# Causal attention: another table of places for the maxima of the next batch

### Which function is being tuned?

```python
x = x + _L0_attn_ref(_layernorm(x), Wq, bq, Wk, bk, Wv, bv, Wo, bo)   # 16 heads of 8
# in _L0_attn_ref:
scores = jnp.einsum('bhqd,bhkd->bhqk', q, k) / math.sqrt(D) + bias     # a slope of each head times |i - j|
scores = jnp.where(causal, scores, -jnp.inf)
probs = jax.nn.softmax(scores, axis=-1)
out = jnp.einsum('bhqk,bhkd->bhqd', probs, v) ...  @ Wo.T + bo
x = x + _L0_ffn_ref(_layernorm(x), ...)      # experts
x = x + _L1_attn_ref(_layernorm(x), ...)     # cosine attention
x = x + _L1_ffn_ref(x, ...)                  # slots
```

### Which lines change?

Two units in place of three stand ahead of the last products of the batch before, and the number of units at each of the three places of heads 0 to 12 is read from a table. The units and their order stay as they were, and so do all other items. The units ahead now also stand in the step that has no scores, where no other item parts them from those that follow.

```diff
-MAX_HEADS = range(0, 13)
-MAX_BEFORE = 3
+MAX_BEFORE = 2
+MAX_AT = ((3, 0, 3), (2, 0, 1), (1, 0, 0), (0, 2, 0), (0, 2, 2), (2, 2, 0), (1, 1, 0), (1, 2, 1), (1, 2, 2), (0, 0, 2),
+          (0, 2, 0), (0, 1, 1), (1, 2, 2))
...
-    slots = [(h, step) for h in MAX_HEADS for step in range(3)]
     work, taken = [], 0
 
-    if front and back:
+    if front:
         taken = MAX_BEFORE
         work += [("max", u) for u in range(taken)]
...
-            if front and (h, n) in slots:
-                upto = (slots.index((h, n)) + 1) * len(MAX_UNITS) // len(slots)
-                work += [("max", u) for u in range(taken, upto)]
-                taken = max(taken, upto)
+            if front and h < len(MAX_AT):
+                work += [("max", u) for u in range(taken, taken + MAX_AT[h][n])]
+                taken += MAX_AT[h][n]
```

### What does the profiler show before the change?

One profiled execution on the slowest core, in us unless ns is written; L12 is line 12 of the kernel. 1 busy time (PEld: TensorE's weight loads), 2 busy tenths in 40 slices (PEclk: granted clock), 3 DMA queues, 4 the chain that ended last, 5 costly groups with the idle time before them and its releaser, 6 DMA issues. The chain is left out here.

```text
span 4470.5 us, 71143 instructions
## 1 busy us (share of the span) xinstructions
PE 3979.3 (89%) x24296; PEld 2398.9 (54%) x24408; DVE 3145.9 (70%) x4707; ACT 2259.9 (51%) x3512; POOL 1978.9 (44%) x1469
## 2 busy tenths in 40 slices
PE   4888888867996799999999999999994999789999
PEld 1544444546995333333333333333333888679998
DVE  4666666653222577777777777777767999789998
ACT  1554555566663455555555555555552333245554
POOL 1000000026402755555555555555413999744444
PEclk9999999989997799999999999999997999899999
DMA  3222222142322000000000000000002000000000
GB/s 75 31 32 33 32 32 32 31 147 71 109 76 65 8 6 6 5 6 5 5 5 5 5 6 6 6 5 5 1 1 66 0 0 0 10 16 8 8 8 9
DMA packets 87457, 108.77 MB, mean 24 GB/s; under 512 B 14529, under 2 KB 59585, under 8 KB 86593
## 3 DMA queue, kind: packets, MB, share of 16 engines
q1 hardware_dynamic: 78994, 88.34, 8.5%
q0 software_dynamic: 8192, 16.79, 1.3%
HBM read 41.13 MB, written 37.75 MB: 18 GB/s over the span
## 5 line engine op out<-in xcount | busy, mean ns | idle before, releaser
L1718 ACT ACTIVATE c_probs<-c_ps_scores,c_shift,c_key_scale 128x512 f32<-128x512 f32 x1024 | 740.1, 773 | 662.1 <-PE c_ps_scores L1774 662.1
L1551 POOL TENSOR_TENSOR c_square<-c_raw 128x512 f32<-128x512 f32 x256 | 287.6, 1123 | 802.0 <-ACT c_raw L1731 801.8
L449 DVE TENSOR_REDUCE a_neg_max<-a_ps_max 128x1 f32<-128x384 f32 (+3 forms) x704 | 428.3, 637 | 264.4 <-PE a_ps_max L580 260.3
L1774 PE MATMUL c_ps_scores<-c_queries,c_keys 64*128 64x512 f32 x2048 | 579.6, 643 | 15.4 <-issue 15.4
L1788 PE MATMUL c_ps_out<-c_probs,c_v 128*64 128x512 f32 x2048 | 555.8, 621 | 1.2 <-DVE c_outT L1681 1.1
L1558 POOL TENSOR_TENSOR c_inverse<-c_norm,c_power 128x8 f32<-128x8 f32 x256 | 554.3, 2165 | 0.6 <-DVE c_norm L1641 0.6
L1675 DVE RECIPROCAL c_rsum<-c_ps_sum 128x512 f32<-128x512 f32 x128 | 429.7, 3357 | 140.3 <-PE c_ps_sum L1798 139.8
L1774 PEld LDWEIGHTS c_ps_scores<-c_queries,c_keys 64*128 64x128 f32 x2048 | 154.3, 185 | 374.6 <-ACT c_probs L1718 206.3
L511 ACT ACTIVATE a_probs<-a_ps_st 128x768 f32<-128x768 f32 x256 | 207.3, 810 | 284.7 <-PE a_ps_st L593 284.7
L578 PE MATMUL a_ps_max<-a_heads_k,a_heads_q 128*128 128x128 bf16 (+3 forms) x992 | 271.1, 311 | 68.7 <-DVE a_neg_max L449 36.2
L2315 POOL TENSOR_TENSOR d_weights<-d_expd,d_total 128x2048 f32<-128x2048 f32 x64 | 231.8, 3622 | 178.4 <-DVE d_total L2351 178.4
(11 more groups left out here) (278 smaller groups left out, 8604.8 us busy)
## 6 DMA issues: line engine op xcount, KB each, us to landing
a_heads_q<-a_parts_q SPq DMA_DIRECT2D x192, 64.0 KB
a_heads_k<-a_parts_k SPq DMA_DIRECT2D x192, 64.0 KB
b_sorted_rows<-b_nothing SPq DMA_DIRECT2D x46, 256.0 KB, 3.1
b_w_in<-b_sorted_rows SPq DMA_DIRECT2D x46, 256.0 KB, 2.8
routed_given<-b_w_in SPq DMA_DIRECT2D x46, 256.0 KB, 2.0
out_dram<-x_rows SPq DMA_DIRECT2D x64, 64.0 KB, 1.5
b_w_in<-in_w_W SPq DMA_DIRECT2D x1, 2048.0 KB, 10.4
b_w<-in_w_W SPq DMA_DIRECT2D x8, 256.0 KB
```

The costliest lines, as they stand in the source:

```text
L449: nc.vector.tensor_reduce(neg_max[:, qt, h:h + k], ps_max[:, u % 2, 0:k * cols].rearrange("p (h c) -> p h c", c=cols), AX.X, ALU.max, nega ...
L1551: nc.gpsimd.tensor_tensor(square[i % 2][:, :], raw[i % RAWS][:, :], raw[i % RAWS][:, :], ALU.mult).then_inc(square_ready, 1)
L1718: nc.scalar.activation(probs[pair % 2][:, kt, odd, :], ps_scores[:, 2 * half + odd, :], ACT.Exp, bias=shift[:, h:h + 1], scale=key_scale[p ...
L1774: last = mm(ps_scores[:, 2 * half + odd, :], keys[par][own, pair, kt * P:(kt + 1) * P], queries[par][own, pair, :], start=True, stop=True)
```

### How long did it take before?

| | before |
|---|---|
| time, median of 3 runs | 4474.54 us (4473.99 to 4474.63) |
| the profiled execution's own time | 4472.4 us |
| span of the profile | 4470.5 us |
| TensorE matmuls busy, share of the span | 3979.3 us, 89% |
| VectorE busy | 3145.9 us, 70% |
| ScalarE busy | 2259.9 us, 51% |
| mean granted TensorE clock | 0.965 |

### Faster or slower?

The edit cost 0.98% of the run time.

| | before | after |
|---|---|---|
| time, median | 4474.59 us (4473.99 to 4475.43) | 4518.51 us (4515.44 to 4520.99) |
| ratio, 95% interval | | 1.0098 [1.008, 1.0115] |
| the profiled execution's own time | 4472.4 us | 4519.47 us |
| span of the profile | 4470.5 us | 4517.6 us |
| TensorE matmuls busy | 3979.3 us | 3980.6 us |

A forecast was written before the change was run, and what follows sets the result against it. The prediction took in-order TensorE, waiting on VectorE's reduces with two buffers, as the bound. Savings of 1.2 and 0.4 us less 0.9 gave -0.7 us a step, times 15 steps about -10 us: 4464 us, between 4442 and 4484.

The forecast's parts named there:

- What bounds the stretch: Causal attention of one batch: TensorE is busiest, runs in order, has two buffers for maxima; a third maximum waits for VectorE.
- Heads 2 and 3 lose their reduce waits, and head 0's wait for ScalarE is filled: Heads 2 and 3 hold fewer maxima, head 0 more: saves 1.2 us a step of reduce waits, 0.4 us of others.
- What comes in heads 0 and 1, 0.9 us a step: Heads 0 and 1 hold nine maxima; two groups of three stall, statistics stand behind six reduces: 0.9 us a step lost.
- Only the 3.8 us a step of old waits can move: No instruction is added or removed, so only TensorE's waits of 2.06, 1.14 and 0.64 us a step can move.
- The way to the other side: VectorE limits heads 0 and 1: stalls 1.0 and 1.5 us against 1.6 saved, about 4488 us; slower given 0.23.

### Why was the prediction wrong?

The main cause of the 44 us: the table hands VectorE its reduces in bursts. A step, one batch's attention, goes through 16 heads with three places each, at which units may stand. A unit is a block of masked scores that TensorE writes into one of two buffers and VectorE reduces to maxima. A reduce takes 0.55 to 0.69 us, longer than TensorE needs for a unit (at most about 0.29 us). With one unit a place TensorE's other scores fill the time; with two or three it runs ahead, stops, and whatever product of VectorE it wants next stands behind the burst. In the profile's waits TensorE lost 2.06 us a step to reduces before and 3.44 after, and to the normalised outputs 0.35 and 1.06. Counted by TensorE's starts, which also catches delays too short for the profile's waits, the step grew by 2.9 us: 0.8 at the reduces, 0.8 at the outputs, 0.4 at other products of VectorE, 0.6 at ScalarE's exponentials, 0.3 at the products with the values.

No one place does it: the table in heads 0 to 3 alone cost 16 us, in heads 4 to 12 alone 25 us, in heads 7 to 12 alone 15 us. That it hangs on the reduces is shown by shortening them: with reduces of 0.69, 0.42 and 0.22 us the same table cost 44, 33 and 22 us. About half of the loss is thus tied to their length. The other half stays with the shortest reduces and is then found at ScalarE's exponentials (0.5 us a step), the addition to x (0.3) and smaller waits, and no longer at the reduces; these too must come from where the units stand among the other work, as the change moves nothing but units, but no run took one of them away by itself.

Point by point:

- *What bounds the stretch* (TensorE in order, two buffers, waits for reduces): right. Reduces of every second column alone took 60 us off the kernel before.
- *Heads 2 and 3 lose their reduce waits, and head 0's wait for ScalarE is filled* (1.6 us a step saved): right. 1.28 us a step of reduce waits in heads 2 and 3 and 0.38 us in head 0 went down to none.
- *What comes in heads 0 and 1, 0.9 us a step*: this term was half of what it should be. The waits there were 0.89 us in head 0 and 0.97 us in head 1, 1.86 together. Moving the layer norm's statistics ahead of the units won 12 us back, so that item was named rightly and priced too low.
- *Only the 3.8 us a step of old waits can move*: false, and the step that failed. The sum took these waits as all there is, and put heads 4 to 12, where the table also makes groups of two, at nothing without a reason. Their waits went from 2.8 to 5.4 us a step, above all by the outputs at head 4 (0.8 us more), which stand behind two reduces of head 3, the reduces in heads 4 to 12 (1.0 us more), the addition to x, and in head 8 the remainder of the queries (0.65 us, for a wait on the keys of 0.64 that went). With heads 4 to 12 alone dealt by the table the kernel lost 25 us.
- *The way to the other side*, VectorE the limit of heads 0 and 1, about 4488 us: with the table in heads 0 to 3 alone the kernel took 4489.7 us. That agreement is in part luck: the rival had stalls of 2.5 us a step in heads 0 and 1, where 1.86 was measured, and it did not name the outputs at head 4, which made up the rest. It covers the smaller part of the loss, and its own 4488 us lay outside the stated range, which ended at 4484.

### What carries over to other kernels?

When two engines hand work over through a few buffers and the receiver is the slower, an even spread can be worth something in itself, 44 us here: before moving units, set the receiver's time in each place beside the sender's own work there, for all places and not only those from which the units are taken. And look at what else stands in the receiver's queue: an item put ahead of a product that the sender needs next can cost the sender most of its length. The layer norm's statistics take about 1.3 us, and moving them out of the way won back 0.8 us a step. Today's waits are no ceiling on what a new order can cost.

### What did the runs show of the hardware?

Units back to back: in the step that has no scores, nothing but units follow one another, and the starts give the pace of the two engines together. TensorE's timeline, units of 512 columns, of the kernel before, and VectorE's (70 to 82 us):

```profile
71.94 0.39 PE L578 MATMUL a_ps_max<-a_heads_k,a_heads_q 128*128 128x512 bf16 x1 [0.23 <-DVE a_neg_max L449]
72.54 0.39 PE L578 MATMUL a_ps_max<-a_heads_k,a_heads_q 128*128 128x512 bf16 x1 [0.15 <-DVE a_neg_max L449]
73.17 0.39 PE L578 MATMUL a_ps_max<-a_heads_k,a_heads_q 128*128 128x512 bf16 x1 [0.19 <-DVE a_neg_max L449]
73.77 0.39 PE L578 MATMUL a_ps_max<-a_heads_k,a_heads_q 128*128 128x512 bf16 x1 [0.15 <-DVE a_neg_max L449]
...
70.65 5.61 DVE L449 TENSOR_REDUCE a_neg_max<-a_ps_max 128x1 f32<-128x384 f32 x9 [0.23 <-PE a_ps_max L580]
```

and the same of the kernel with the old places and reduces of every eighth column:

```profile
78.70 0.38 PE L578 MATMUL a_ps_max<-a_heads_k,a_heads_q 128*128 128x512 bf16 x1
79.17 0.39 PE L578 MATMUL a_ps_max<-a_heads_k,a_heads_q 128*128 128x512 bf16 x1
79.46 0.39 PE L578 MATMUL a_ps_max<-a_heads_k,a_heads_q 128*128 128x512 bf16 x1
79.69 0.22 PE L580 MATMUL a_ps_max<-a_mask_qk,a_identb 128*128 128x128 bf16 x1
79.93 0.39 PE L578 MATMUL a_ps_max<-a_heads_k,a_heads_q 128*128 128x512 bf16 x1
...
80.22 0.39 PE L578 MATMUL a_ps_max<-a_heads_k,a_heads_q 128*128 128x512 bf16 x1
...
79.65 0.51 DVE L449 TENSOR_REDUCE a_neg_max<-a_ps_max 128x1 f32<-128x64 f32 x2 [0.25 <-PE a_ps_max L580]
```

With whole reduces a unit takes (73.77 - 71.94)/3 = 0.61 us. VectorE does not pause there: nine reduces, the first of 384 columns, in 5.61 us, 0.62 each, so this pace is VectorE's own. With eighths two units take 79.93 - 79.17 = 0.76 us, 0.38 each, in turns of 0.29 and 0.47; TensorE's own time is thus at most about 0.29 us, and with a reduce of only 0.22 us two buffers still do not run at its pace. VectorE now idles for 0.25 us before every second reduce. A buffer's round trip accounts for the 0.76 us: the unit that starts at 79.46 has its last matmul at 79.69, its reduce, the second of the pair, ends at 79.65 + 0.51 = 80.16, and the unit that takes over its buffer starts at 80.22. None of TensorE's rows in this kernel shows a wait, though its starts come unevenly. The Trainium skill, "Perfetto Trace Analysis", section "Tensor Engine Instruction (MATMUL, LD_WEIGHTS)", says that the end of a TensorE instruction is a model and not observed; starts, as here, are then the safer reading. No run here shows where the ends lie.

The reduce's time is 0.69, 0.55, 0.42 and 0.35 us for 512, 384, 256 and 192 columns, a fixed part of about 0.16 us and 1.04 ns a column, which gives the 0.22 us of 64 columns too. The shapes that read every second or eighth column of PSUM lie on the line of those that read all, so the stride cost nothing that shows; this is what let the runs shorten the reduces. The Trainium skill, "VectorE: DVE Perf Modes", section "The TRN2 errata — SBUF-src ops pay a fixed extra latency per instruction", gives 120 cycles and one a column at 0.96 GHz for a PSUM source; by it 512 columns would be 0.66 us, an estimate, 0.03 us below the trace.
